# Recommendation tower: the order of out1, look-ups, compares and relu copies over the periods, and two buffers of look-up ids

**Profiler page.** One profiled execution on the slowest core, in us unless ns is written; L12 is line 12 of the kernel. 1 busy time (PEld: TensorE's weight loads), 2 busy tenths in 40 slices (PEclk: granted clock), 3 DMA queues, 4 the chain that ended last, 5 costly groups with the idle time before them and its releaser, 6 DMA issues.

```text
span 803.5 us, 16758 instructions
## 1 busy us (share of the span) xinstructions
PE 691.7 (86%) x5568; PEld 586.9 (73%) x5568; DVE 638.0 (79%) x1061; ACT 540.7 (67%) x1163; POOL 516.4 (64%) x488
## 2 busy tenths in 40 slices
PE   1305856999899998999899998999899999999897
PEld 1304645888788886888688887888688878888786
DVE  4619779798978999698978899798978897888800
ACT  3014756776867787577867786777767786788742
POOL 6777777777777777777777777777777781000000
PEclk9999978999999999999999999999999999999999
DMA  7289979577859787596959696687949695864000
GB/s 179 47 135 242 168 206 134 127 136 175 131 135 161 161 157 161 117 146 140 141 126 152 148 169 150 144 146 154 146 115 156 136 154 118 156 142 132 1 5 1
DMA packets 209048, 109.46 MB, mean 136 GB/s; under 512 B 175596, under 2 KB 185001, under 8 KB 208886
## 3 DMA queue, kind: packets, MB, share of 16 engines
q1 hardware_dynamic: 193170, 104.52, 62.8%
q0 software_dynamic: 15488, 4.00, 7.3%
q10 hardware_dynamic: 356, 0.52, 0.3%
HBM read 99.00 MB, written 9.97 MB: 136 GB/s over the span
## 4 chain that ended last, share of the span: by engine, by line
PE 49%; POOL 15%; DVE 14%; issue 11%; ACT 5%; DMA 3%; SPq 1%; DVEq 0%; ACTq 0%; POOLq 0%
POOL emb L418 15%; PE acc L786 11%; DVE lo L607 7%; PE px L739 7%; PE px L740 6%; PE mid L767 6%; PE px L741 6%; PE acc L803 3%; DVE onehot L575 3%; PE acc L814 3%; ACT hi L432 2%; DVE ring L602 2%; PE mid L749 2%; PE px L734 2%; PE mid L754 1%
## 5 line engine op out<-in xcount | busy, mean ns | idle before, releaser
L418 POOL DMA_INDIRECT emb<-in_tbl,idx x484 | 516.2, 1067 | 150.2 <-issue 146.1
L432 ACT ACTIVATE hi<-ring 128x512 fp32r<-128x512 f32 x384 | 232.0, 605 | 144.7 <-DVE ring L602 79.7
L607 DVE TENSOR_TENSOR lo<-ring,hi 128x512 fp32r<-128x512 f32 x384 | 262.4, 683 | 64.1 <-ACT hi L432 63.2
L602 DVE TENSOR_TENSOR ring<-ops 128x512 f32<-128x512 f32 x384 | 269.2, 701 | 43.8 <-DMA ops<-eT 25.9
L739 PE MATMUL px<-hi,w0h 128*128 128x512 f32 x384 | 164.2, 428 | 2.3 <-DVE lo L607 2.3
L786 PE MATMUL acc<-gram,w1T 128*128 128x128 f32 x1248 | 158.4, 278 | 0.0
L786 PEld LDWEIGHTS acc<-gram,w1T 128*128 128x128 f32 x1248 | 149.5, 191 | 11.2 <-issue 7.7
L740 PE MATMUL px<-hi,w0l 128*128 128x512 f32 x384 | 157.0, 409 | 0.0
L741 PE MATMUL px<-lo,w0h 128*128 128x512 f32 x384 | 155.4, 405 | 0.0
L432 ACT ACTIVATE gram<-mid 128x960 f32<-128x960 f32 (+1 forms) x128 | 83.4, 711 | 43.0 <-PE mid L767 43.0
L767 PE MATMUL mid<-diag,xT 64*128 64x160 f32 x1024 | 88.1, 311 | 26.2 <-ACT diag L505 20.7
(11 more groups left out here) (67 smaller groups left out, 604.8 us busy)
## 6 DMA issues: line engine op xcount, KB each, us to landing
ops<-eT SPq DMA_DIRECT2D x465, 156.0 KB
emb<-in_tbl,idx POOLq DMA_INDIRECT x484, 5.8
ops<-eT SPq DMA_DIRECT2D x155, 44.0 KB
eT<-emb SPq DMA_DIRECT2D x14, 312.0 KB
eT<-emb SPq DMA_DIRECT2D x14, 296.0 KB
idb<-in_idsT SPq DMA_DIRECT2D x16, 256.0 KB
w1T<-in_W1T SPq DMA_DIRECT2D x1, 2496.0 KB
ops<-eT SPq DMA_DIRECT2D x24, 78.0 KB
```

Source lines behind the costliest of these rows:

```text
L418: pool.indirect_dma_start(out=emb[:, n, f, :], out_offset=None, in_=tables[f], in_offset=bass.IndirectOffsetOnAxis(ap=idx[:, n, f:f + 1], ...
L432: return act.activation(dst, src, ACT.Copy)
L602: dve.tensor_tensor(ring[c % RING][:, :], ops[:, b, n, columns(k)], ops[:, b, m, columns(k)], ALU.mult).then_inc(product, 1)
L607: dve.tensor_tensor(lo[:, c, :], ring[c % RING][:, :], hi[:, c, :].bitcast(F32), ALU.subtract).then_inc(lo_ready, 1)
```

**Starting point.**

- median of three runs: 806.12 us (803.91 to 808.31)
- the profiled execution: 805.3 us, span 803.5 us
- mean granted TensorE clock: 0.972
- TensorE busy: 691.7 us (86%)
- VectorE busy: 638.0 us (79%)
- ScalarE busy: 540.7 us (67%)
- GpSimd busy: 516.4 us (64%)

**Reference program.**

```python
e = stack([tbl_f[ids[:, f]] for f in range(39)], axis=1)        # (2048, 39, 16)
x = e
for W in (W0, W1):                                              # (128, 39*39), (128, 128*39)
    inter = (x[:, :, None, :] * e[:, None, :, :]).reshape(B, x.shape[1] * 39, 16)
    x = einsum('bid,hi->bhd', inter, W)
    outs.append(x.sum(axis=-1))
h = concatenate([outs[0], outs[1], dense_ctx], axis=1)          # (2048, 272)
h = maximum(h @ W_top1 + b_top1, 0.0)                           # 512
h = maximum(h @ W_top2 + b_top2, 0.0)                           # 256
y = h @ W_top3                                                  # 1
```

**Modification.** The compares of a tile are spread over blocks 0, 1 and 2 of the four in place of 0 and 1, and the look-up goes from block 2 to block 3. The out1 products of the first tile of a pair start in period 5 in place of 6, with other shares per period; out0's copies move from (5, 9) to (7, 9). The second half's relu copies stand behind the diagonal in ScalarE's queue. Look-up ids have two buffers. The first two tiles' fields are written to `eT` by groups, with the first tile's groups between the loads of ids. The buffers of out0 and z1 lie in halves of `h1h` and `h1l`.

```diff
-COMPARE_AT = {(0, 0): 0, (0, 1): 1, (0, 3): 2, (0, 4): 3, (1, 0): 4, (1, 1): 5, (1, 3): 6, (1, 4): 7}
-
-OUT1 = {(6, 0): (0, 0, 6), (6, 1): (0, 6, 13), (7, 0): (0, 13, 19), (7, 1): (0, 19, 26), (8, 0): (0, 26, 32), (8, 1): (0, 32, F),
-        (9, 0): (1, 0, 6), (9, 1): (1, 6, 13), (10, 0): (1, 13, 19), (10, 1): (1, 19, 26), (11, 0): (1, 26, 32), (11, 1): (1, 32, F)}
-OUT0_AT, Z1_AT = (5, 9), (8, 11)
+COMPARE_AT = {(0, 2): 0, (0, 3): 1, (0, 5): 2, (1, 0): 3, (1, 4): 4, (2, 0): 5, (2, 2): 6, (2, 4): 7}
+LOOK_AT = 3
+
+OUT1 = {(5, 1): (0, 0, 15), (6, 1): (0, 15, 18), (7, 0): (0, 18, 20), (7, 1): (0, 20, 22), (8, 0): (0, 22, 30), (8, 1): (0, 30, F),
+        (9, 0): (1, 0, 7), (9, 1): (1, 7, 15), (10, 0): (1, 15, 22), (10, 1): (1, 22, 30), (11, 0): (1, 30, 35), (11, 1): (1, 35, F)}
+OUT0_AT, Z1_AT = (7, 9), (8, 11)
...
+    def which(it, t, g):
+
+        return g if isinstance(it, int) and it * PAIR + t < PAIR else t % 2
...
-        idb = sb("idb", [P, LOOK * TB], F16)
+        idb = sb("idb", [P, 2, LOOK * TB], F16)
...
+        o0h, o0l = (h1h[:, m, :].rearrange("p (n b) -> p n b", b=TB) for m in (2, 3))
+        z1h, z1l = (h1l[:, m, :].rearrange("p (n b) -> p n b", b=TB) for m in (2, 3))
...
-                wait(sp, hot, lookups(it, t) + g)
+                wait(sp, hot, lookups(it, t) + g - 1)
...
-            load_idb(0, 0, 1)
             load_idb(0, 1, 0)
+            sp.wait_ge(look_kept, lookups(0, 1))
+            put_rows(0, GROUPED[0])
             load_idb(0, 1, 1)
+            sp.wait_ge(first_gathered[0], 16 * len(GROUPED[1]))
+            put_rows(0, GROUPED[1])
             load_idb(0, 2, 0)
-            put_first(0)
+            sp.wait_ge(gathered[0], landed(0, 0, 0))
+            put_rows(0, GROUPED[2])
...
-                mlp, s = of_pair(it, p, L1_AT + 1)
-                if mlp:
-                    first_relu(s, 1)
                 if there or done:
                     wait(act, turned, count(it, PB, p + 1))
...
                         op = act.activation(diag[:, k % 2, :, b, 0:F], src, ACT.Copy, scale=own[:, b:b + 1])
                     op.then_inc(diag_ready, 1)
+                mlp, s = of_pair(it, p, L1_AT + 1)
+                if mlp:
+                    first_relu(s, 1)
...
                     if mlp:
                         t = PAIR * s + n
-                        wait(act, l1_done, count(it, 2, 2 * s))
+                        wait(act, l2_done, count(it, 1, s))
...
-                    wait(dve, idb_in, 16 * (lookups(it, t) + g + 1))
+                    first = isinstance(it, int) and it * PAIR + t < PAIR
+                    wait(dve, idb_in[which(it, t, g)], 16 * (t + 1) if first else count(it, 16, 16 * (t // 2 + 2)))
...
-                    look, t = ahead(it, p, 2)
+                    look, t = ahead(it, p, LOOK_AT)
                     if look and c == 3:
                         keep_looked(it, t, 0)
...
-                look, t = ahead(it, p, 2)
+                look, t = ahead(it, p, LOOK_AT)
                 if look:
                     look_up(it, t, 0)
```

More of the change, by code:

```diff
@@ L239, in build @@
         gather_open = sem("gather_open")
-        idb_in, hot, looked, look_kept = sem("idb_in"), sem("hot"), sem("looked"), sem("look_kept")
+        idb_in = [sem(f"idb_in{n}") for n in range(2)]
+        hot, looked, look_kept = sem("hot"), sem("looked"), sem("look_kept")
         tabs_in, tabs_top, tabs_rest, tabs_mid, tabs_low = sem("tabs_in"), sem("tabs_top"), sem("tabs_rest"), sem("tabs_mid"), sem("tabs_low")
@@ L303, in load_idb @@
                 n = len(span) * TB
-                sp.dma_start(idb[:, 0:n], src.broadcast_to([P, n])).then_inc(idb_in, 16)
+                b = which(it, t, g)
+                sp.dma_start(idb[:, b, 0:n], src.broadcast_to([P, n])).then_inc(idb_in[b], 16)
             def load_dense(it, s):
@@ L325, in put_rows @@
                     sp.dma_start(eT[n, at + a:at + e, :].rearrange("f (b d) -> b f d", d=D), emb[:, n, a:e, :]).then_inc(eT_in[n], 16)
[L327 to L334, removed]
             def load_ops(it, h):
@@ L352, in _ @@
             load_idb(0, 0, 0)
+            load_idb(0, 0, 1)
             for rows in (slice(0, 112), slice(112, KT)):
@@ L380, in _ @@
             sp.dma_start(w1T[:, :, :].rearrange("p j h -> p (j h)"), dram["W1T"]).then_inc(w1_in, 16)
-            put_first(1)
+            sp.wait_ge(look_kept, lookups(0, 2))
+            put_rows(1, GROUPED[0])
+            sp.wait_ge(first_gathered[1], 16 * len(GROUPED[1]))
+            put_rows(1, GROUPED[1])
+            sp.wait_ge(gathered[1], landed(0, 1, 1))
+            put_rows(1, GROUPED[2])
             load_ids(0, 3)
@@ L574, in compare @@
                 for c in chunks:
-                    op = dve.tensor_scalar(onehot[0:KT, c, 0:n], idb[0:KT, 0:n], numb[0:KT, c:c + 1], None, ALU.is_equal)
+                    op = dve.tensor_scalar(onehot[0:KT, c, 0:n], idb[0:KT, which(it, t, g), 0:n], numb[0:KT, c:c + 1], None, ALU.is_equal)
                 if chunks[-1] == C - 1:
```

**Outcome.** The edit saved 4.6% of the run time.

The changed kernel took 768.58 us (median of four runs, 767.53 to 770.20) where the kernel before took 806.13 us: a ratio of 0.9544 (95% interval 0.9520 to 0.9568), or 37.6 us less. It is faster, as forecast, but by more than the range of 773 to 796 us held.

The account below looks back on a forecast made before the run. The prediction took TensorE to bound the kernel, with 3.86 us of gaps per pair. Five pairs give 20 us, the pair without compares about 2, the start 1 to 3: 806 - 24 = 782 us, range 773 to 796.

Parts of the forecast that it names:

- what bounds the kernel, and what is at stake: Steady pair of 88.70 us: TensorE bounds, busy 84.84 us; at most 3.86 us of gaps plus 1.5 us of clock can return.
- the share that returns: Steady pairs: 4 of the 5.4 us at stake come back in each, 20 us over five pairs.
- how long the new pace runs: Five pairs give 20 us, the one without compares about 2; the start, where fields leave earlier, gives 1 to 3.
- the compares, the look-up and the relus: Compares go three, two, three; look-up leaves the period of out1 and W_top2; diagonal no longer behind relus; most gaps should close.
- The rival: Later look-up delays field writes, VectorE waits some 2 us per tile for operands: about 815 us; chance of slower 0.06.

**Why the time fell further than predicted.**

**The main cause is the place of the out1 products.** With the out1 table alone the kernel before went from 804.54 to 784.89 us; with that table alone put back the changed kernel went from 768.6 to 800.71 us. In the kernel before, TensorE had 6.90 us of work in period 5 and 15.85 us in period 6, where look-up, out1 and W_top2 came together. In the long period ScalarE waited up to 3.8 us for TensorE and VectorE up to 4.4 us for ScalarE; ahead of the next starved place VectorE was then nearly full (10.45 us of work in 11.1), and TensorE waited for it. Fifteen of 78 out1 products now stand at the end of period 5, ahead of the product of the squares that opens period 6, and periods 6 and 7 have 7 of them in place of 26. With this table alone periods 5 and 6 take 11.85 and 12.04 us, and the wait for the squares is gone; with the rest of the change they take 10.39 us each.

**Right: what bounds the kernel, and what is at stake.** The prediction took TensorE as the bound and counted, in a pair of 88.70 us, 3.86 us of gaps and 1.5 us of lost clock, 5.4 us together. The changed pair takes 83.25 us, 5.45 us less, with 77.6 us of VectorE work in it as before.

**Wrong: the share that returns.** The prediction expected 4 of the 5.4 us per pair. It gave no reason for keeping back 1.4 us of them, though its own count of 10 to 11 us of TensorE work in every period came out (10.2 to 10.8 us in a steady pair). All of it returned: 5.34 us in the mean of five pairs, 26.7 us where 20 stood. The gaps left are 0.39 us per pair, and TensorE's busy time fell by 1.98 us with the same number of matmuls. The clock's part of this is about the 1.5 us of the prediction: in the changed kernel with the old out1 table a pair with the dip has 84.5 us of TensorE work, and one without it 82.9 us. VectorE has only 0.71 us less work per period than a period lasts (10.41 less 77.58/8), and that was enough.

The clock went with the starved place. In the kernel before TensorE waited 1.66 us for the diagonal and, 1.4 us of work later, 1.48 us for the squares; right behind these waits, from 399.42 to 402.86 us, the granted clock was 0.53, near the lower of its two levels (1.2 and 2.4 GHz), and from 402.90 us on it was 0.99. The granted 0.85 from which the prediction worked out its 1.5 us is the mean over a stretch of 11.1 us around it. With the one wait of 1.7 us for the diagonal left, in the kernels with the out1 table alone and with the relu copies put back, the clock stayed at 1.00 in every steady pair. The Trainium skill, "TensorE: Matmul & The Clock Gate", "What's actually happening", states that the clock is throttled by default and that activity releases it. The traces agree in kind: the clock of 0.53 stands right behind 3.1 us of waits, and no such stretch is left in the steady pairs of the changed kernel.

**Wrong: how long the new pace runs.** The prediction let the faster turns begin at the first W_top2 product, at 232 us, and gave 1 to 3 us for all that lies ahead of it, since the chain of waits there ran through the gathers and the dense load. The changed kernel was 7.4 us ahead at that product. Of these, 5.1 us come from the six periods ahead of it, which hold the starved place once and already run at the steady pace (68.1 in place of 73.2 us), and the gathers did not hold them back. The other 2.3 us are no more than what the starts of two executions differ by. The sum had 2 us where 7.4 us came; with the 6.7 us of the step above this is 12 of the 13.4 us by which the forecast missed. The first tile's earlier writes show no gain: with them put back behind the loads of ids the kernel took 769.02 us, not to be told from 768.58 us. (The fields went out in groups before, too; new is only where these writes stand in the queue.)

**Right in kind: the compares, the look-up and the relus.** With compares and look-up put back the changed kernel lost 4.9 us (773.48 us), 0.7 us in most pairs; with the relu copies in front of the diagonal again it lost 11.9 us (780.50 us), as TensorE waited 1.7 us per pair for the diagonal, where the out1 products stand behind that wait in its queue and can't fill it. But these sums hold only in this order. The relu order alone, in the kernel before, gave nothing (806.87 beside 804.54 us): the wait for the diagonal went to 0.2 us and that for the squares rose from 1.5 to 2.9 us. By the timed runs the 37.6 us are thus 19.6 us of out1, 11.9 us of the relu order once out1 is in place and 4.9 us of compares and look-up; what is left, about 1 us, is less than these runs can tell. Each of the three figures holds to 2 or 3 us, as wide as the intervals of the ratios are.

**The rival did not come.** It was a later look-up that delays the fields and makes VectorE wait some 2 us per tile for operands. In the changed pair TensorE waited 0.2 us for the looked-up fields to leave their bank, and VectorE's list of waits there has none for operands, though the DMA share rose from 0.80 to 0.82. In one of the five pairs, of 83.69 us, the chain of waits ran through a write of fields (13.76 us) and a load of dense values (7.50 us); it was 0.4 us longer than the others.

What stays open: how much of the 4.9 us belongs to the compares and how much to the look-up, and where the first layer-0 product's lead comes from (62.2 to 63.8 us in five executions with the new start or most of it, 65.5 to 66.8 us in three with the old one). With two buffers the second group of look-up ids is also loaded ahead of the tables, which would be a candidate. Neither was tried apart. No run shows either that the move of out0's copies, or the new places of the out0 and z1 buffers, cost or gave anything.

**What to carry to other kernels.**

When the bounding engine shows gaps in one stretch of a loop, list its work by period and move pieces that may run anywhere (here out1) into the poor period, ahead of the wait that they are to fill. A wait that stands ahead of them in the queue, as the diagonal's here, they can't fill; it has to be shortened by itself, and only then is that worth something. A wait taken away where the engine has nothing else to do turns into the next wait, so a part that gives nothing alone can be worth 1.5% later. Price a starved stretch with the clock that it costs, and count the steady pace from the first steady period, not from the first landmark in the chain.

**What the runs showed of the hardware.**

With the same gaps in every pair (2.5 us for the squares), the granted clock dipped in three of six pairs of one execution (0.98 over the pair) and stayed at 1.00 in the other three. Over whole runs it differed as well: nine of the ten runs of the changed kernel with the old out1 table lay from 793 to 804 us, with mean clocks of 0.978 to 0.957, where four runs of the changed kernel kept within 2.7 us.

The gathers of GpSimd got faster though nothing in them changed. Their mean was 1067 ns in the kernel before, 1056 ns with compares and look-up put back, and 1074 and 1065 ns in the kernel before with out1 or the relus moved; it was 1004 to 1014 ns in the four kernels with the compares spread. Between the starts of the first and the last gather the time fell as well, from 662.6 to 633.4 us for the same 484. So it goes with where the compares and the look-up stand; no run moved one without the other. The Trainium skill, "GPSIMD Engine Reference", "Specifications", states that GpSimd shares its SBUF interfaces with VectorE and contends with some of its instructions; these numbers fit that, but no run here shows which instruction held a gather. The slower gathers cost the kernel before no time that the steady pairs show: in those of either kernel VectorE waited for nothing but ScalarE's high parts.
